# Scores one block at a time, a centre row for each batch, spread parameter rows, ScalarE diagonals and new order tables in an eight-core perceiver layer

**Profile.** How to read it: one execution, slowest core, us unless ns; L and a number is a source line. 1 busy time by engine, 2 the same in 40 slices (tenths; PEclk the granted TensorE clock), 3 DMA queues, 4 the chain that set the end, 5 groups by cost and what they waited for, 6 DMA issues and landing times.

```text
span 280.9 us, 3788 instructions; the slowest of 8 cores (274.0 to 280.9 us)
## 1 busy us (share of the span) xinstructions
PE 252.9 (90%) x1276; PEld 197.7 (70%) x1276; DVE 188.7 (67%) x354; ACT 151.5 (54%) x260; POOL 151.7 (54%) x130
## 2 busy tenths in 40 slices
PE   6867979949986999999999979999998987899996
PEld 5765758738764788868878758867765745579994
DVE  1337685986689999999489995489873147436121
ACT  5064688656859676766559864478613001217330
POOL 2102889884879535534846936557898077600000
PEclk9979799995999999999999999999997999899999
DMA  5960000560005200000000040319933000000000
GB/s 94 272 191 0 0 1 10 162 202 34 1 0 211 91 0 2 1 0 0 2 1 0 0 149 2 150 45 288 384 105 134 0 2 0 0 2 0 2 0 19
DMA packets 5380, 17.98 MB, mean 64 GB/s; under 512 B 1513, under 2 KB 2415, under 8 KB 4082
## 3 DMA queue, kind: packets, MB, share of 16 engines
q1 hardware_dynamic: 4930, 17.73, 19.7%
q10 hardware_dynamic: 432, 0.02, 0.1%
HBM read 17.62 MB, written 0.13 MB: 63 GB/s over the span
## 4 chain that ended last, share of the span: by engine, by line
PE 56%; DVE 16%; ACT 9%; POOL 7%; issue 7%; DMA 3%; ACTq 0%; DVEq 0%; POOLq 0%
PE bank L117 30%; PE late_bank L1202 4%; DMA mask<-in_mask 3%; ACT stage L237 3%; DVE diag L734 3%; PE late_bank L1220 2%; PE sbank L1220 2%; POOL stage L256 2%; DVE bank L719 2%; PE bank L775 2%; PE bank L785 2%; POOL val L537 1%; PE sbank L1202 1%; ACT probT L608 1%; DVE running L680 1%
## 5 line engine op out<-in xcount | busy, mean ns | idle before, releaser
L117 PE MATMUL bank<-qkT,keyT 128*128 128x512 f32 x312 | 84.1, 413 | 1.4 <-DVE running L680 1.2
L117 PE MATMUL bank<-probT,val 128*128 128x512 f32 x312 | 79.9, 402 | 2.9 <-DVE o_all L741 2.2
L117 PEld LDWEIGHTS bank<-qkT,keyT 128*128 128x128 f32 x312 | 58.9, 194 | 17.6 <-DVE running L680 2.6
L117 PEld LDWEIGHTS bank<-probT,val 128*128 128x128 f32 x312 | 57.8, 188 | 19.0 <-issue 5.2
L680 DVE SCALAR_TENSOR_TENSOR running<-bank,bias,running 128x512 f32<-128x512 f32 x48 | 35.8, 747 | 16.5 <-ACT sT_high L587 9.4
L543 POOL TENSOR_TENSOR probT<-sT_low,probT 128x512 fp32r<-128x512 f32 x26 | 33.6, 1294 | 24.2 <-ACT probT L608 23.6
L543 POOL TENSOR_TENSOR probT<-sT_high,probT 128x512 fp32r<-128x512 f32 x26 | 33.6, 1304 | 20.7 <-ACT probT L608 20.6
L587 ACT ACTIVATE sT_low<-bank,bias 128x512 f32<-128x512 f32 x26 | 17.7, 682 | 11.5 <-PE bank L117 11.3
L271 POOL TENSOR_TENSOR stage<-stage,g1b 128x1024 f32<-128x1024 f32 x6 | 14.4, 2398 | 17.5 <-ACT g1b L561 11.8
L608 ACT ACTIVATE probT<-sT_low 128x512 fp32r<-128x512 f32 x26 | 16.2, 627 | 10.5 <-PE bank L117 10.4
L608 ACT ACTIVATE probT<-sT_high 128x512 fp32r<-128x512 f32 x26 | 16.3, 627 | 8.6 <-PE bank L117 8.3
(11 more groups left out here) (189 smaller groups left out, 386.3 us busy)
## 6 DMA issues: line engine op xcount, KB each, us to landing
w<-in_w SPq DMA_DIRECT2D x8, 1024.0 KB, 5.1
stage<-in_ctx SPq DMA_DIRECT2D x6, 512.0 KB, 6.6
wq<-in_wq SPq DMA_DIRECT2D x2, 512.0 KB, 10.9
wk<-in_wkT SPq DMA_DIRECT2D x2, 512.0 KB, 10.6
wv<-in_wv SPq DMA_DIRECT2D x1, 1024.0 KB, 7.5
wout<-in_wout SPq DMA_DIRECT2D x1, 1024.0 KB, 10.3
wqk<-in_wqk SPq DMA_DIRECT2D x1, 512.0 KB, 11.5
wvs<-in_wvs SPq DMA_DIRECT2D x1, 256.0 KB, 11.7
```

The lines of the kernel that those rows point to most:

```text
L117: mm = pe.matmul(out, weights(a), moving(b), start=first and n == 0, stop=last and n == 2)
```

**Old kernel.**

| | before |
|---|---|
| time, median of 3 | 283.37 us (280.18 to 284.77) |
| the profiled execution: its time, its span on the slowest core | 282.67 us, 280.9 us |
| spans of the eight cores | 274.0 to 280.9 us |
| granted TensorE clock, mean of each core | 0.963 to 0.987 |
| busy: TensorE matmul, weight load | 252.9 us (90%), 197.7 us (70%) |
| busy: VectorE, ScalarE, GpSimd | 188.7 us (67%), 151.5 us (54%), 151.7 us (54%) |

**Computes.**

```python
# x: (16, 64, 256), context: (16, 1601, 256), mask: (16, 1601)
x = x + xattn(context, layernorm(x), mask, ...)   # 16 heads of 64, 64 latents against 1601 keys + the 64 latents
x = x + attn(layernorm(x), ...)                   # causal self-attention with rope, 16 heads of 16
x = x + ffn(layernorm(x), ...)                    # 4 experts of 256 -> 1024 -> 256, gates from the top 2

# xattn
xn, ln_lat = layer_norm(x, g1, b1), layer_norm(latents, g2, b2)
q = ln_lat @ Wq
kv = concatenate([xn, ln_lat], 1) @ Wkv
k, v = split(kv, 2)
weight = einsum('bhld,bhnd->bhln', q * scale, k * scale)
weight = softmax(where(full_mask, weight, neg))
out = einsum('bhln,bhnd->bhld', weight, v) @ Wout

# ffn, with c the experts' output for a zero input and c_sum its sum over the experts
out = einsum('nk,nkd->nd', gates, y_sel - c_sel + c_sum)
```

**Patch.** Block by block scores: all 13 tiles of block 0, then block 1, and so on. Each batch entry has its own centre row, so that of the second is loaded early. The gain and bias rows are spread over the partitions by a DMA and no longer by TensorE and a ScalarE copy; the mask is handled later on VectorE. The second halves of `wq` and `wk` are loaded after the context rows. The small statistics (negated mean, variance plus epsilon) and the latents' gain go from VectorE to GpSimd. The diagonals that spread row maxima and row sums go from VectorE to ScalarE, and the maximum with the centre's mask goes into the first score tile. The constant row is made in quarters, eight of them among the steps of the cross-attention and two in the tail. TensorE gets more warm-up transposes, three sets of them (`W`) in its list. All lists of steps are new.

```diff
@@ -34,7 +34,7 @@
 EPS = 1e-5
 GROUPS = [(0, 4), (4, 8), (8, 12), (12, 13)]
 STAT = [*range(1, CH + 1), 0]
-WARM, WARM_Q = 8, 20
+WARM, WARM_Q = 17, 24
 HL3 = ((0, 0), (0, 1), (1, 0))
 FIRST = 2 * CH
-SCORES = [(q, c) for a, z in ((0, 4), (4, 8), (8, 13)) for q in range(2) for c in range(a, z)]
-SCORES += [(q, c) for q in range(2, BLOCKS) for c in range(CH)]
+SCORES = [(q, c) for q in range(BLOCKS) for c in range(CH)]
 SCORE = {t: n for n, t in enumerate(SCORES)}
...
 ORDER = plan("""
-    Q0 Q1 K0.0.0 K0.0.1 q1 G0 G1 S0 Q2 S1 Q3 S2 K0.1.0 S3 K0.1.1 S4 S5 S6 S7 K0.2.0 S8 K0.2.1 S9 S10 K0.3.0 S11 S12 S13 S14 S15
-    K1.0.0 S16 K1.0.1 S17 S18 S19 K1.1.0 S20 K1.1.1 S21 S22 X0 S23 S24 M0 K1.2.0 K1.2.1 S25 K1.3.0 V0 X1 S26 V1 V2 M1 S27
-    V3 S28 V4 S29 V5 V6 S30 V7 S31 V8 S32 V9 S33 V10 Y0 V11 S34 V12 R0 S35 S36 V13 V14 S37 V15 S38 V16 S39 V17 V18 S40 X2
-    V19 S41 M2 V20 S42 V21 S43 V22 V23 Y1 S44 V24 S45 V25 R1 S46 S47 V26 V27 S48 V28 S49 V29 V30 S50 V31 S51 V32 V33 X3
-    V34 V35 M3 V36 Y2 V37 V38 R2 V39 V40 V41 V42 V43 V44 V45 V46 V47 V48 V49 Y3 V50 V51 R3
+    W6.0 Q0 Q1 W16.1 K0.0.0 K0.0.1 W8.2 q1 S0 S1 S2 S3 K0.1.0 K0.1.1 Q2 S4 S5 S6 S7 K0.2.0 K0.2.1 Q3 S8 S9 S10 K0.3.0 S11
+    S12 S13 S14 X0 S15 S16 M0 S17 S18 S19 S20 V0 S21 K1.0.0 V1 V2 S22 K1.0.1 V3 S23 V4 V5 S24 S25 S26 V6 K1.1.0 X1 S27 V7
+    K1.1.1 S28 V8 M1 S29 V9 S30 K1.2.0 V10 Y0 S31 K1.2.1 V11 R0 V12 S32 S33 S34 V13 V14 S35 V15 K1.3.0 S36 V16 S37 V17 V18
+    S38 V19 S39 X2 S40 S41 M2 V20 V21 S42 V22 Y1 V23 S43 S44 R1 V24 S45 S46 V25 S47 S48 S49 V26 S50 S51 V27 V28 X3 V29 V30
+    M3 V31 V32 V33 V34 V35 Y2 V36 V37 V38 V39 V40 V41 V42 R2 V43 V44 V45 V46 Y3 V47 V48 R3 V49 V50 V51
...
+    norm0.13 qT0 norm0.0 norm0.1 norm0.2 norm0.3 Q0 Q1 K0.0.0 norm0.4 K0.0.1 norm0.5 norm0.6 norm0.7 S0 qT1 val0.0 S1
+    norm0.8 S2 S3 K0.1.0 K0.1.1 norm0.9 norm0.10 Q2 norm0.11 norm0.12 S4 S5 S6 S7 K0.2.0 K0.2.1 val0.1 S8 S9 S10 K0.3.0 Q3
+    S11 S12 norm1.13 S13 norm1.0 norm1.1 S14 X0 S15 S16 val0.2 E0.0 H0 S17 norm1.2 norm1.3 norm1.4 S18 E0.1 S19 H1 S20 H2
+    norm1.5 S21 E0.2 H3 E0.3 K1.0.0 H4 val0.3 S22 E0.4 H5 norm1.6 S23 H6 norm1.7 K1.0.1 S24 H7 norm1.8 M0 S25 S26 H8
...
+    moments0.4.0 moments0.0.0 moments0.0.1 moments0.1.0 mask0 moments0.1.1 centre0.0 Q0 Q1 K0.0.0 K0.0.1 moments0.2.0
+    moments0.2.1 S0 moments0.3.0 S1 S2 S3 K0.1.0 K0.1.1 moments1.4.0 S4 moments1.0.0 S5 S6 S7 K0.2.0 K0.2.1 Q2
+    moments1.0.1 S8 S9 S10 K0.3.0 Q3 S11 moments1.1.0 S12 moments1.1.1 S13 X0 S14 S15 D0.0 S16 D0.1 S17 D0.2 S18 sum0 S19
+    sum1 S20 D0.3 moments1.2.0 S21 D0.4 moments1.2.1 K1.0.0 S22 sum2 sum3 D0.5 sum4 K1.0.1 sum5 S23 S24 sum6 S25 sum7 S26
+    sum8 X1 K1.1.0 moments1.3.0 D0.6 sum9 sum10 S27 K1.1.1 D1.0 S28 D1.1 S29 sum11 sum12 S30 Y0 sum13 D1.2 sum14 K1.2.0
...
 POOL = plan("""
-    dev0.0 gain0.0 dev0.1 ck0 lo0.0 centre0.1 dev0.2 dev0.3 gain0.1 centre0.2 centre0.3 lo0.1 gain0.2 lo0.2 lo0.3 dev1.0
-    ck1 centre1.0 dev1.1 gain1.0 centre1.1 dev1.2 dev1.3 gain1.1 centre1.2 centre1.3 gain1.2 L0 L1 L2 L3 L4 L5 L6 L7 L8 L9
-    L10 L11 L12 L13 L14 L15 L16 L17 L18 L19 lo1.0 L20 L21 L22 L23 L24 lo1.1 L25 L26 L27 lo1.2 L28 lo1.3 L29 L30 L31 L32
-    L33 L34 L35 L36 L37 L38 L39 L40 L41 L42 L43 L44 L45 L46 L47 L48 L49 L50 L51
+    dev0.0 dev0.1 gain0.0 centre0.1 dev0.2 lo0.0 dev0.3 lat0 centre0.2 gain0.1 ck0 centre0.3 lo0.1 gain0.2 dev1.0 dev1.1
+    lo0.2 L0 centre1.0 L1 L2 L3 L4 dev1.2 L5 lo0.3 L6 gain1.0 centre1.1 L7 L8 const0.0 L9 centre1.2 ck1 L10 gain1.1 dev1.3
+    L11 L12 const0.1 L13 L14 centre1.3 L15 const0.2 L16 L17 L18 L19 const0.3 L20 gain1.2 L21 lo1.0 L22 L23 lo1.1 const1.0
+    L24 const1.1 L25 L26 lo1.2 L27 const1.2 lo1.3 L28 const1.3 L29 L30 L31 L32 L33 L34 L35 L36 L37 L38 L39 L40 L41 L42 L43
+    L44 L45 L46 L47 L48 L49 L50 L51
...
     def load_centre(self, sp, b):
 
-        for g in range(4):
-            sp.wait_ge(self.keys_done[g], b)
-        sp.wait_ge(self.xn0_done, b)
-        sp.dma_start(self.raw[:, 13, :], self.rows[b, LAST, :].partition_broadcast(P)).then_inc(self.rows_in[4], 16)
+        sp.dma_start(self.raw[:, CH + b, :], self.rows[b, LAST, :].partition_broadcast(P)).then_inc(self.rows_in[4], 16)
...
-        if g == 3 or g < 3 and part == 1:
-            cols = self.columns(g)
-            dve.wait_ge(self.stat_step, before + 2 * len(chunks))
-            dve.tensor_scalar(self.negmean[:, cols], self.mv[:, cols, 0], -1.0, None, ALU.mult).then_inc(self.var_done, 1)
-            dve.tensor_scalar(self.veps[:, cols], self.mv[:, cols, 1], EPS, None, ALU.add).then_inc(self.var_done, 1)
...
-        pool.wait_ge(self.var_done, 8 * b + 2 * g + 2)
+        pool.wait_ge(self.stat_step, 2 * (CH + 1) * b + 2 * (GROUPS[g][1] + 1))
 
         upto(pool, self.norm_done, 14 * b)
+        pool.tensor_scalar(self.negmean[:, cols], self.mv[:, cols, 0], -1.0, None, ALU.mult)
+        link(pool.tensor_scalar(self.veps[:, cols], self.mv[:, cols, 1], EPS, None, ALU.add))
         link(pool.tensor_tensor(self.rstd[:, cols], self.veps[:, cols], self.W["neghalf"][:, cols], ALU.pow))
         pool.tensor_tensor(self.shift[:, cols], self.rstd[:, cols], self.negmean[:, cols], ALU.mult).then_inc(self.rstd_done, 1)
...
     def _(sp):
         sp.dma_start(x[:, :], ins["x"]).then_inc(x_in, 16)
-        sp.dma_start(pack[:, 4 * D:5 * D], ins["ctx"][0, LAST:N, :]).then_inc(centre_in, 16)
+        sp.dma_start(pack[:, :], ins["ctx"][0, LAST:N, :]).then_inc(centre_in, 16)
         F.load_rows(sp, 0, 0)
         sp.dma_start(wq[:, 0, :, :], ins["wq"][:, 0, :, :]).then_inc(W["wq_in"][0], 16)
         sp.dma_start(wk[:, 0:PAIRS // 2, :], ins["wkT"][:, 0:PAIRS // 2, :]).then_inc(W["wk_in"][0], 16)
-        sp.dma_start(wq[:, 1, :, :], ins["wq"][:, 1, :, :]).then_inc(W["wq_in"][1], 16)
-        sp.dma_start(pack[:, 0:4 * D], ins["pack"]).then_inc(W["pack_in"], 16)
-        sp.dma_start(wk[:, PAIRS // 2:PAIRS, :], ins["wkT"][:, PAIRS // 2:PAIRS, :]).then_inc(W["wk_in"][1], 16)
         F.load_rows(sp, 0, 1)
+        sp.dma_start(W["g1b1"][:, :], ins["g1b1"].partition_broadcast(P)).then_inc(W["g1b1_in"], 16)
         F.load_rows(sp, 0, 2)
         F.load_rows(sp, 0, 3)
+        sp.dma_start(wq[:, 1, :, :], ins["wq"][:, 1, :, :]).then_inc(W["wq_in"][1], 16)
+        sp.dma_start(wk[:, PAIRS // 2:PAIRS, :], ins["wkT"][:, PAIRS // 2:PAIRS, :]).then_inc(W["wk_in"][1], 16)
+        sp.dma_start(W["g2b2"][:, :], ins["g2b2"].partition_broadcast(P)).then_inc(W["g2b2_in"], 16)
...
-        dve.wait_ge(mask_in, 16)
-        dve.tensor_scalar(W["bias"][:, :, :].rearrange("p b c -> p (b c)"), mask8[:, :], -NEG, NEG, ALU.mult, ALU.add
-                          ).then_inc(W["bias_done"], 1)
...
+def constant_part(pool, link, W, e, t):
+
+    cpart, cacc, n = W["cpart"], W["cacc"], 4 * e + t
+    pool.wait_ge(W["gb_done"], 1)
+    pool.wait_ge(W["w2_in"][e], 16)
+    pool.wait_ge(W["c_step"], n + 1)
+    link(pool.tensor_tensor(cpart[:, :, :], W["w2"][e][:, 2 * t:2 * t + 2, :],
+                            W["gb"][:, e, 2 * t:2 * t + 2].unsqueeze(2).to_broadcast([P, 2, D]), ALU.mult))
+    link(pool.tensor_tensor(cpart[:, 0, :], cpart[:, 0, :], cpart[:, 1, :], ALU.add))
+    pool.tensor_tensor(cacc[:, :], cacc[:, :], cpart[:, 0, :], ALU.add).then_inc(W["c_step"], 1)
...
+            if kind == "lat":
+                pool.wait_ge(W["g2b2_in"], 16)
+                step(pool.tensor_tensor(lat[:, :], lat[:, :], W["g2b2"][:, 0:D], ALU.mult))
+                pool.tensor_tensor(lat[:, :], lat[:, :], W["g2b2"][:, D:2 * D], ALU.add).then_inc(W["lat_done"], 1)
+            if kind == "const":
+                constant_part(pool, step, W, *at)
...
-            if kind == "G":
-
-                act.wait_ge(W["gb_full"], 1)
-                act.activation(W["g1b1"][:, :], bank[3][:, :], ACT.Copy).then_inc(W["g1b1_done"], 1)
...
+            if kind == "X":
+                q, = at
+                act.wait_ge(top_read, q + 1)
+                diag_free(act, (kind, q))
+                for t in range(4):
+                    act.activation(diag[:, t, :], ident[:, :], ACT.Copy, scale=top[q % 2][:, t:t + 1]).then_inc(top_diag, 1)
+            if kind == "Y":
+                q, = at
+                act.wait_ge(total_inv, q + 1)
+                diag_free(act, (kind, q))
+                for t in range(4):
+                    act.activation(diag[:, t, :], ident[:, :], ACT.Copy, scale=rtotal[:, t:t + 1]).then_inc(total_diag, 1)
...
-            if kind == "lat":
-
-                dve.wait_ge(W["gb_full"], 2)
-                step(dve.tensor_tensor(lat[:, :], lat[:, :], bank[3][:, 0:D], ALU.mult))
-                dve.tensor_tensor(lat[:, :], lat[:, :], bank[3][:, D:2 * D], ALU.add).then_inc(W["lat_done"], 1)
+            if kind == "mask":
+                dve.wait_ge(W["mask_in"], 16)
+                dve.tensor_scalar(bias[:, :, :].rearrange("p b c -> p (b c)"), W["mask8"][:, :], -NEG, NEG, ALU.mult, ALU.add
+                                  ).then_inc(W["bias_done"], 1)
...
```

(124 more changed lines are left out.)

22 lines of the change are left out of this document (1 added, 21 removed).

**After the run.** Run time went down by 6.9%.

The kernel after takes 263.35 us (median of 4 runs, 261.44 to 266.11) against 283.21 us beside it: a ratio of 0.931, 95% interval 0.9185 to 0.9434. The ratios in this document compare runs in which neither half of the chip ran longer at a lower clock than the other, so they are not exactly quotients of the medians. The profiled execution took 264.29 us with a span of 262.5 us.

A forecast was written before the change was run, and what follows sets the result against it. The prediction took TensorE to bound the cross-attention where fed, and summed 283.4 - 2.5 (earlier scores) - 12 (waits) - 2 (tail) + 0.5 (warm-ups, stalls) to about 267 us, with 258 to 277 us for 8 times in 10.

The forecast's parts named there:

- TensorE bounds the cross-attention: Cross-attention: TensorE limits it where fed; of 185.8 us some 21 us are waits, gaps and lowered clock.
- Block 0 scored alone: Cross-attention: first maxima after 15 tiles, not 23, and values filling TensorE earlier remove 12 us of the 21 us waits.
- Scores 2.5 us sooner: Start of cross-attention: without two spreading matmuls and the copies between them, scores begin about 2.5 us sooner.
- The second group's transposes ready about 8 us earlier: Before the scores: GpSimd's gain skips the copied row, second group's deviation precedes it; transposes ready about 8 us earlier.
- VectorE loses the diagonals: VectorE's work: the diagonals leave this engine; the prediction gave this no size.
- The tail 2 us shorter by moving the constant steps: Tail: five large constant steps become two small ones, saving about 2 us.
- Extra warm-ups and the new order's stalls: Whole kernel: added warm-ups and stalls of the new order cost 0.5 us.
- The other side, GpSimd falling behind: Cross-attention: eight quarters, 22 us, delay low halves and values; 14.5 us lost, late keys add 4, 286 us; no own chance.

**Why the forecast held, and where a step of it missed.**

The main cause of the measured 19.9 us is the new order of the steps. With the score order and lists of before, and the rest of the change kept in a form that burdens no engine (the constant row in the tail, the diagonals on VectorE from a PSUM operand), the kernel took 279.04 us; with the new lists and the same constant row it took 260.77 us. Every core shows it: the cross-attention, from the first score tile to its last matmul, lasts 183.8 to 186.0 us in the kernel before, 182.4 to 184.7 us with the old lists and 165.7 to 166.9 us with the new ones. The gain survives only because the diagonals, the 128x128 matrices by which TensorE spreads row maxima and row sums, no longer wait on VectorE for GpSimd: put back on VectorE in their old form they made it 281.65 us, and with one operand taken from PSUM instead 266.18 us. The two effects don't add. The order with the old diagonals left 1.4 us of gain, within the noise, and the other operations with the old lists 4.0 us.

- *TensorE bounds the cross-attention, and of its 185.8 us some 21 us are waits, gaps and lowered clock.* It held: the stretch is 170.4 us now, so 15.4 us of them are gone. With the new lists and the constant row in the tail it is 166.3 us by the median of the cores, near the 164 us of work alone (145 us for scores and values, an estimated 19 us for the rest) from which the 21 us came.
- *Block 0 scored alone, its maxima after 15 tiles and not 23, values filling TensorE earlier: 12 us.* The mechanism held, the size was 3 us low, and 6 to 7 us low where the constant row is left in the tail (184.9 to 166.3 us by the medians). The first maxima come at 54.72 us, the first values at 64.10 us, and the tiles between them belong to the second block of the same batch entry, so nothing new has to be ready. In the old order three score tiles of that entry are left when the first maxima are taken, and the next entry's scores stand in TensorE's list behind the first value tile. Moving the next entry's key steps later alone, with interleaved scores, left 277.29 us.
- *Scores 2.5 us sooner.* It was 1.3 us in the chain, 1.7 us by the median of the cores. The two spreading matmuls are gone, but `wq`'s second half now comes after the context rows, and TensorE waits 2.3 us for it, to 23.2 us.
- *The second group's transposes ready about 8 us earlier.* GpSimd had their rows ready 11.5 us earlier (25.83 and not 37.36 us), but TensorE runs them only 5.3 us earlier, behind four score tiles.
- *VectorE loses the diagonals.* This is the step that failed: it stood in the text without a price, and it decides whether there is a gain at all (281.65 against 263.35 us). On VectorE each takes 0.27 us alone, and up to 2.38 us while GpSimd works; 32 of them took 13.3 us in the kernel before and 21.7 us in the new lists, where GpSimd is busy for 57% of the span and not 54%. A wait of VectorE held the broadcast, the softmax and the values behind it. The Trainium skill, page "SBUF — State Buffer", section "Who interferes with whom", says that a VectorE `tensor_scalar` in its two-port mode and a GpSimd instruction take the shared port pair in turn, each for its whole length, while a VectorE instruction with at most one SBUF input outside that mode doesn't contend. By that rule the diagonals from PSUM should not wait, and the trace agrees: 0.340 to 0.353 us for all 32. In one place the trace differs from it: beside a GpSimd step of 1.04 us on only 128x4 numbers, four diagonals of the old form took 0.88 us together and did not wait.
- *The tail 2 us shorter by moving the constant steps.* The tail was 1.6 us shorter on the slowest core, where the granted clock fell to 0.66 between 220 and 230 us, and 2.4 us by the median of the cores. Part of it was the same contention: in the kernel before, its `xn` step took 1.98 us on VectorE beside a 1.89 us GpSimd step, and it takes 0.41 us now. But the term counted only the tail. Made as eight quarter steps among GpSimd's work for the cross-attention, the constant row cost that stage 4.4 us: put back into the tail it left 260.77 us in all. The first quarter waits 3.77 us for weights that arrive late, and the low halves of the probabilities queue behind it.
- *Extra warm-ups and the new order's stalls, 0.5 us.* Without the warm-ups the kernel took 265.01 us, no difference outside the intervals. The stalls were the quarters' 4.4 us.
- *The other side, GpSimd falling behind with 22 us of quarters, 286 us.* It does fall behind, but mainly once: between 90 and 110 us TensorE does 57 score and value matmuls, and 75 with the constant row in the tail. It cost 4.4 of the gained microseconds and not all.

So the total landed 3.7 us under the forecast because a larger gain of the order met a cost of the quarters that the sum had left out. Two errors ran against each other, and that the sum came this near is in part luck. Open: how much the old diagonals cost within the old lists alone, and which of the many moves in the lists, beyond the block order, matter; neither was tried.

**What to carry to other kernels.**

Give an engine that works in a fixed order something that needs nothing new to do while a long chain (here maxima, shift, exponential, split) fills: finish one block, then start its chain beside the next block of the same data. Where GpSimd is busy, look for short VectorE instructions whose longest time is many times their shortest; give them one PSUM operand or another engine before judging a new order by its time, since here they hid its whole gain. When work moves from a tail into a busy stage, price it there too, with the arrival of its inputs.

**What the runs showed of the hardware.**

VectorE's 128x128 `tensor_scalar` from SBUF took 0.274 us with GpSimd idle. Beside GpSimd steps on 128x512 numbers or more it waited for the end of the step: four in a row took 5.58 us beside four GpSimd steps. Beside a 1.04 us GpSimd step on 128x4 numbers four took 0.88 us. A `scalar_tensor_tensor` that writes the same tile from one PSUM and one SBUF operand took 0.340 to 0.353 us at any time. Eight cores at once held a granted clock of 1.00 from 30 to 188 us of the kernel after, with 72 matmuls of 512 columns in 16.50 us, 0.229 us each, in the densest long stretch of the slowest core. On the slowest core the clock was 0.66 between 60 and 70 us before, around a TensorE idle of 3.4 us, and 0.66 again between 220 and 230 us in the tail after.
